# One semaphore wait per freeing engine in a two-layer decoder kernel, where there was one per bank

### What does this kernel compute?

```python
def _L0_xattn_ref(hidden_states, key_value_states, wq, wk, wv, wo, norm_w):     # 16 heads of 64
    normed = hidden_states * jax.lax.rsqrt(var + EPS) * norm_w
    q = split_heads(normed @ wq)
    k = split_heads(key_value_states @ wk)
    v = split_heads(key_value_states @ wv)
    scores = jnp.einsum('bhqd,bhkd->bhqk', q, k)
    attn = jax.nn.softmax(scores.astype(jnp.float32), axis=-1).astype(scores.dtype)
    ctx = jnp.einsum('bhqk,bhkd->bhqd', attn, v)
    ...
    return hidden_states + ctx @ wo

def _L1_xattn_ref(x_e, x, ...):                                                 # 16 heads of 16
    h = _mha(_ln(x, ln1_g, ln1_b), _ln(x, ln1_g, ln1_b), mq_w, ..., causal=True)
    x = x + h @ m_proj_w + m_proj_b
    h = _mha(_ln(x, ln2_g, ln2_b), x_e, cq_w, ..., causal=False)
    x = x + h @ c_proj_w + c_proj_b
    h = jax.nn.relu(_ln(x, ln3_g, ln3_b) @ f_w1 + f_b1) @ f_w2 + f_b2
    return x + h

x = _L0_xattn_ref(x, ctx_1024, ...)
x = _L1_xattn_ref(ctx_1024, x, ...)
```

### Which lines change?

`landed` on TensorE and `summed` on ScalarE now go through `latest`. For each source bank it is known which engine frees it and at which place of that engine's order; of all source banks freed by one engine only the latest is waited for. Before, there was one wait for each different bank. `landed` also no longer leaves out a bank that is the first one the step takes itself. The orders, banks and signals are the same.

```diff
--- before.py
+++ after.py
@@ -409,6 +409,29 @@
         return self.past.of.get(step) if self.past else None
 
 
+FREED_BY_DVE = ("turn", "pv", "pv0", "ct", "qs0", "wo", "proj", "f2", "h")
+
+
+def freeing_places(plan):
+
+    places = {}
+    for engine, items in (("act", plan.act), ("dve", plan.dve)):
+        for k, (step, part, tag) in enumerate(items):
+            if (step[0] in FREED_BY_DVE) == (engine == "dve"):
+                places[(step, tag), 0 if engine == "dve" or part == "" else part] = (engine, k)
+    return places
+
+
+def latest(found):
+
+    last = {}
+    for current, u in found:
+        for (s, v, _), (engine, k) in zip(u["bank"], u["freed"]):
+            if engine not in last or (current, k) > last[engine][0]:
+                last[engine] = ((current, k), s, v)
+    return [(s, v) for _, s, v in last.values()]
+
+
 class Counts:
 
 
@@ -427,6 +450,10 @@
                     value = turn * per_turn[ring][s] + value
                     total = turn * sum(per_turn[ring]) + total
                 of[key][ring][j] = (s, value, total)
+        places = freeing_places(plan)
+        for key, u in of.items():
+            if "bank" in u:
+                u["freed"] = [places.get((key, j)) for j in range(len(u["bank"]))]
         self.views = {}
         for tag in {key[1] for key in plan.steps}:
             older = past.views[past_tags[tag]] if past and tag in past_tags else None
@@ -928,12 +955,7 @@
 
             def summed(c, reader):
                 found = [(st in c.of, c.source(st)) for st in LOOP_ORDER if st[0] in SUMMED[reader[1]]]
-                taken = [u for _, u in sorted((x for x in found if x[1]), key=lambda x: (x[0], x[1]["place"]))]
-                last = {}
-                for of in taken:
-                    for s, v, _ in of["bank"]:
-                        last[s] = v
-                for s, v in last.items():
+                for s, v in latest([x for x in found if x[1]]):
                     act.wait_ge(free[s], v)
 
             def ring_free(step):
@@ -1343,14 +1365,9 @@
 
             def landed(c, u, reader):
 
-                last = {}
                 found = [(st in c.of, c.source(st)) for st in sources(reader)]
-                for _, taken in sorted((x for x in found if x[1]), key=lambda x: (x[0], x[1]["place"])):
-                    for s, v, _ in taken["bank"]:
-                        last[s] = v
-                for s, v in last.items():
-                    if s not in [x[0] for x in u["bank"][:1]]:
-                        pe.wait_ge(free[s], v)
+                for s, v in latest([x for x in found if x[1]]):
+                    pe.wait_ge(free[s], v)
 
 
             def have(n):
```

### What does the profiler show before the change?

One profiled execution on the slowest core, in us unless ns is written; L12 is line 12 of the kernel. 1 busy time (PEld: TensorE's weight loads), 2 busy tenths in 40 slices (PEclk: granted clock), 3 DMA queues, 4 the chain that ended last, 5 costly groups with the idle time before them and its releaser, 6 DMA issues.

```text
span 5087.9 us, 144854 instructions
## 1 busy us (share of the span) xinstructions
PE 4849.1 (95%) x47160; PEld 3927.0 (77%) x47160; DVE 3099.6 (61%) x8003; ACT 3923.6 (77%) x16437; POOL 538.5 (11%) x845
## 2 busy tenths in 40 slices
PE   8999999999999999999999999999999999999996
PEld 7987777777777777777777777777777777777775
DVE  4345666666566656666666666566656666666664
ACT  2247888888888878887888788888878887788784
POOL 0001111111111111111111101111111111111100
PEclk9999999999999999999999999999999999999998
DMA  6640001000000000000000000000000000001000
GB/s 229 217 142 24 23 20 27 25 21 23 26 26 18 25 26 26 18 26 25 23 20 27 25 23 20 27 25 21 23 26 26 18 25 25 26 17 27 25 19 7
DMA packets 220219, 183.58 MB, mean 36 GB/s; under 512 B 111312, under 2 KB 203920, under 8 KB 219856
## 3 DMA queue, kind: packets, MB, share of 16 engines
q1 hardware_dynamic: 219856, 180.29, 11.9%
HBM read 105.43 MB, written 74.81 MB: 35 GB/s over the span
## 4 chain that ended last, share of the span: by engine, by line
issue 64%; PE 23%; POOL 7%; DVE 4%; ACT 0%; POOLq 0%; DMA 0%; DVEq 0%; SPq 0%; ACTq 0%
PE ps L1381 6%; PE ps L1383 5%; PE ps L1382 5%; POOL small L877 4%; PE ps L1577 3%; POOL xr L892 3%; PE ps L1495 2%; DVE z L1161 1%; POOL x L898 1%; DVE coTl L1170 1%; PE ps L1389 1%; DVE stats L1139 1%; DVE mv L1143 0%; PE ps L1594 0%; PE ps L1485 0%
## 5 line engine op out<-in xcount | busy, mean ns | idle before, releaser
L925 ACT ACTIVATE ps<-ps,negmax 128x77 f32<-128x77 f32 (+2 forms) x6144 | 2074.0, 373 | 241.1 <-DVE negmax L1175 238.9
L925 ACT ACTIVATION_READ_ACCUMULATOR ps<-ps,negmax 128x1 f32 x6144 | 1510.9, 250 | 0.0
L1175 DVE TENSOR_REDUCE negmax<-ps 128x4 f32<-128x308 f32 (+2 forms) x1792 | 937.2, 561 | 316.2 <-PE ps L1485 211.8
L877 POOL TENSOR_TENSOR small<-small 128x1 f32<-128x1 f32 (+1 forms) x448 | 264.1, 590 | 3378.6 <-DVE small L1149 1826.2
L1019 ACT ACTIVATE probs<-ps 128x512 f32<-128x512 f32 x768 | 396.9, 609 | 92.2 <-PE ps L1566 90.4
L905 ACT COPY probs<-ps 77x512 f32<-77x512 f32 x512 | 290.2, 598 | 185.9 <-PE ps L1528 185.9
L1485 PE MATMUL ps<-k0bd,q0T 128*128 128x154 f32 x2048 | 367.2, 306 | 1.9 <-ACT ps L925 0.9
L1170 DVE TENSOR_TENSOR aTl<-ps,aTh 128x256 fp32r<-128x256 f32 x256 | 107.8, 422 | 370.5 <-ACT aTh L905 370.5
L1485 PEld LDWEIGHTS ps<-k0bd,q0T 128*128 128x128 f32 x2048 | 286.7, 190 | 60.1 <-issue 44.5
L1251 DVE RECIPROCAL over<-sums 128x4 f32<-128x4 f32 x512 | 89.8, 175 | 365.9 <-ACT ps L925 352.1
L1381 PE MATMUL ps<-zTh,hi_f 128*128 128x256 f32 x1024 | 306.0, 299 | 3.9 <-issue 1.0
(11 more groups left out here) (226 smaller groups left out, 13077.3 us busy)
## 6 DMA issues: line engine op xcount, KB each, us to landing
keys_of<-kring SPq DMA_DIRECT2D x128, 154.0 KB, 1.9
k0bd<-keys_of SPq DMA_DIRECT2D x128, 154.0 KB, 3.2
v<-values_of SPq DMA_DIRECT2D x64, 308.0 KB
xin<-x_dram SPq DMA_DIRECT2D x64, 256.0 KB, 2.6
values_of<-vring SPq DMA_DIRECT2D x64, 256.0 KB
x<-x_dram SPq DMA_DIRECT2D x64, 256.0 KB, 2.6
out<-xr SPq DMA_DIRECT2D x64, 256.0 KB, 2.5
cross_keys<-kcring SPq DMA_DIRECT2D x32, 308.0 KB, 2.4
```

Of the source, the lines that this page charges most:

```text
L877: nc.gpsimd.tensor_tensor(rstd[:, stage, ts], veps[:, stage, ts], minus_half[:, ts], ALU.pow).then_inc(rstd_ready[stage], 1)
L925: ins = nc.scalar.activation(scores, scores, ACT.Exp, bias=negmax[w][:, t, h:h + 1], accum_out=sums[w][:, t, h:h + 1])
L1175: nc.vector.tensor_reduce(dst, bank(s)[:, 0:heads * width].rearrange("p (h k) -> p h k", h=heads), AX_X, ALU.max, negate=True).then_inc(ma ...
```

### How long did it take before?

| what | value |
|---|---|
| median of 3 executions | 5093.22 us (5092.25 to 5093.71) |
| the profiled execution: its time, its span | 5089.65 us, 5087.9 us |
| granted TensorE clock, mean | 0.993 |
| TensorE matmul busy | 4849.1 us (95%), 47160 instructions |
| ScalarE busy | 3923.6 us (77%), 16437 instructions |
| VectorE busy | 3099.6 us (61%), 8003 instructions |
| chain of waits: issue, PE, POOL, DVE | 64%, 23%, 7%, 4% |
| TensorE idle ahead of line 1495, put down to VectorE | 54.6 us, 61 times |
| TensorE idle ahead of line 1389, put down to VectorE | 33.2 us, 68 times |
| TensorE idle ahead of line 1594, "issue" | 24.6 us, 63 times |

### Did it help?

New time over old: 0.9977, so close to no change.

| | before | after |
|---|---|---|
| median | 5093.63 us (19 runs, 5090.12 to 5095.39) | 5081.76 us (19 runs, 5078.25 to 5083.97) |
| profiled execution, its span | 5089.65, 5087.9 us | 5082.86, 5081.1 us |
| all instructions | 144854 | 143280 |
| TensorE idle ahead of the line of step pv.1.1 ("issue") | 24.6 us, 63 times | 1.2 us, once |
| median time of a loop turn | 73.27 us | 73.09 us |

The ratio is 0.9977 (95% interval 0.9970 to 0.9984): 11.9 us faster. A turn is counted here from the first matmul of pv.1.0 to that of the next turn. Its median fell by 0.17 us, and 61 of those are 10.6 us. The two profiled executions differ by 6.8 us only, as the one of before, 5089.65 us, was a fast one of its kernel; their 61 turns together took 4470.8 us before and 4460.9 after. The granted TensorE clock was 0.993 and 0.991 in them.

What follows compares the result with a forecast made beforehand. TensorE was taken to bound the loop, busy 4849.1 of 5087.9 us; 0.27 + 0.3 + 0.15 less 0.15 us gave 0.57 us in 61 turns, 35 us, of which 28 were kept: 5065 us, range 5035 to 5089.

Steps and rivals of the forecast that it cites:

- the biggest term: At pv.1.1, whose bank the last exponential frees: five of six further waits vanish, 5 x 54 = 0.27 us a turn.
- The 54 ns: Upper bound per satisfied wait, from some 190 waits between 4.67 us and TensorE's first transpose at 15.07 us.
- The step that failed: In f2 and wo.0, late first matmuls behind short ones: two, two and three waits vanish, perhaps 0.3 us a turn.
- The further 0.15 us expected from other steps: Gain per turn put on the steps other than pv.1.1, f2 and wo.0: 0.15 us.
- The remark that a run of long products hides its waits: Within such runs nothing to gain: wo.1's first matmul keeps the 0.12 us pitch in spite of four waits.
- 7 new waits: TensorE waits added per batch where the bank taken is the source's own; 0.15 us a turn deducted for them.
- 7 of 35 us: Part of the 35 us gain returning as waits for VectorE's low halves and z, leaving 28 us.
- The argument for slower: Removed waits all hidden, seven new ones exposed: 7 x 54 ns x 61 = 23 us, 5116 us; slower by over 0.2%: 0.06.
- Its share: ScalarE drops 14 waits in front of its two logarithms, but has slack.

### Why the direction was right and the size too large

**Main cause.** The kernel became 11.9 us faster, 5093.63 to 5081.76 us, because TensorE's sequencer goes through one instruction instead of five between the signal of the last exponential and the step pv.1.1 (probabilities times values of the self attention): 145 ns instead of 513. With the new rule for that step alone the kernel took 5080.8 us, as much as the whole change gains; with everything changed but that step it took 5103.1 us, slower than before. With that step's old waits written twice, which adds three instructions of 106 ns, it took 5114.6 us: 0.32 us in each of 61 turns, 19.6 of the 21.3 us lost. The loading of instructions, which the change also moved, is not the cause: with ScalarE's waits alone changed its packets fell from 325 to 25 and the time stayed at 5092.5 us, and with pv.1.1 alone changed they stayed at 325 and the gain was there.

**The place of the biggest term was right, and its price too low.** The prediction held that six waits stand behind the blocking one at pv.1.1, that five of them vanish, and that each costs at most 54 ns: 0.27 us a turn. The trace has one of the six handled before the blocking one, and 0.37 us gained: four fewer instructions of about 92 ns. The 54 ns came from the start of the kernel, 190 waits in 10.4 us, as if each wait were handled by itself. But there the values waited for are constants and two waits share a semaphore instruction of 106 ns. In the loop a wait's value depends on the turn and may need a register instruction, which takes 92 ns and had one wait at pv.1.1. Nor does each wait have an instruction: 29 fewer waits a turn made 14 fewer instructions, as waits share instructions and steps share values. Counting waits is not counting instructions.

**The step that failed: 0.3 us a turn expected from three products, f2.0 and f2.1 (the second of the feed-forward part) and wo.0 (the first output projection).** The prediction read the late first matmul, and the 0.23 us from it to the next where 0.12 us is the rule, as waits. Both distances are the same after: 304 ns into f2.1 and 268 ns into wo.0, then 226 and 223 ns to the second matmul. Removing two or three waits there gave nothing. The records show why: before the change the last separate wait or register instruction stood 1.12 us ahead of f2.1 and 0.50 us ahead of wo.0 (medians), while the matmul ahead of each started 0.30 and 0.27 us before it. TensorE still had matmuls to start when its sequencer was done with them. The 0.20 to 0.23 us to the second matmul stand at all 13 places of a turn where a product of three matmuls follows a step of another kind, in both kernels, also where no wait changed, as at the head of the query projection q0.3 (0.22 us); what makes them was not tried. The further 0.15 us expected from other steps did not show up in the turn either. The remark that a run of long products hides its waits was right: ahead of wo.1 the last separate instruction for them is handled 1.6 us before the first matmul. It holds for nearly all steps: an idle gap is a cost of waits only where the sequencer is the one that is late.

**A cost that the prediction did not have.** It counted 7 new waits at 0.15 us a turn; the trace has 42 gone and 13 new. It missed what the removed ones leave behind. Of the new ones two are seen exposed: at pv.1.1 itself, which waits for its own bank twice and keeps one separate instruction for it (0.05 us), and ahead of the scores step qs0.0.1 (0.07 us). Leaving all 13 out brought these two steps 0.05 and 0.1 us forward and the turn nothing (5080.5 us, not told apart from 5081.8), for the next product waits for VectorE. With everything but pv.1.1 changed, the loss came mostly from two steps whose blocking wait now has a register computation behind it: qs2.1, the scores of the second cross attention (its value for bank 0 used to be at hand from a wait of an earlier step, now removed), 0.06 us, and k1, the keys of the self attention, 0.07 to 0.08 us. Together 0.13 of the 0.17 us a turn that everything but pv.1.1 costs. With the first of them put back, and the new waits left out, 5103.1 us became 5095.9; the 0.09 us a turn that stay in its profile arise at k1.

**What came back as waits.** The forecast let 7 of 35 us return, 0.11 of 0.57 us a turn. More than half of the real gain at pv.1.1 was lost. Of 0.37 us that pv.1.1 is earlier in the turn, 0.07 went at once to a wait for VectorE's normalized probabilities (0.34 us idle ahead of the transposes, where there was none), because TensorE's order has them between pv.1.1 and the projection behind it, which is 0.30 us earlier. That 0.30 us is what reaches the z (normalized activations) of the next stage; 0.06 goes at qs2.1 and the rest by k1, and 0.17 is left, 10.6 us over 61 turns. The 0.18 us that TensorE was ahead in between and lost waiting for z was never on the path.

**The argument for slower.** It had the seven new waits cost 23 us and all removed ones nothing. The part of the change outside pv.1.1 did make the kernel 9.9 us slower, but mostly by the displaced computations.

**ScalarE.** Its share was put at nothing, on the ground of slack. With it alone the kernel took 5092.5 us against 5093.2, ratio 0.9998 (0.9989 to 1.0007).

**Left open.** By medians, everything beside pv.1.1 costs 9.9 us without the change of pv.1.1, and only about 1 us with it (5081.8 against 5080.8). The profile with pv.1.1 alone shows a turn 0.11 us shorter than the full change, 6.7 us in 61 turns, but it is the fastest of nine executions; what lengthens the turn in the others, and so makes most of the difference vanish, was not traced.

### What carries over to other kernels?

In these runs a satisfied wait cost time only where it was handled between the signal that the engine was really waiting for and the instruction that it lets go. So look for steps that start some tenths of a microsecond after their last operand is ready, and take from there what waits and register computations can go. To let the wait that ends last be the last instruction, with all others ahead of it, follows from this but was not tried. Elsewhere nothing was gained by removing waits. In a hardware loop a removed wait can also push the computation of its value to a worse place, so such a rule is better applied to the one exposed step and compared with the others left as they were.

### What did the runs show of the hardware that was not expected?

- TensorE's register instruction in the loop takes 92 ns and a separate semaphore instruction 106 ns where they are exposed. A semaphore instruction takes two waits in the same time: at the start 190 satisfied waits against constants fit into 10.4 us, 55 ns each, and at pv.1.1 six repeated waits cost 0.32 us.
- Two or three waits fewer ahead of f2.1 and wo.0 did not bring their start nearer to the matmul ahead (304 and 268 ns, before and after), while at pv.1.1 each instruction counted in full. Before the change the last wait instruction stood 1.12 us ahead of f2.1 and 0.50 us ahead of wo.0, with matmuls still to be started behind it.
- Eleven instructions fewer on ScalarE in a turn took the packets of the instruction queue from 325 to 25, and the time did not change (ratio 0.9998).
